# Products of ones on TensorE at the seams of a twelve-sublayer decoder

**Profile.** How to read it: one execution, slowest core, us unless ns; L and a number is a source line. 1 busy time by engine, 2 the same in 40 slices (tenths; PEclk the granted TensorE clock), 3 DMA queues, 4 the chain that set the end, 5 groups by cost and what they waited for, 6 DMA issues and landing times. The chain is left out here.

```text
span 5091.7 us, 63762 instructions
## 1 busy us (share of the span) xinstructions
PE 4342.9 (85%) x23432; PEld 2333.7 (46%) x23432; DVE 2631.3 (52%) x5937; ACT 1908.5 (37%) x3552; POOL 990.6 (19%) x1124
## 2 busy tenths in 40 slices
PE   6798889889679888988967988898896898889888
PEld 3454444643344444464344544446434454444643
DVE  6656343744655634364465563436446555343644
ACT  3243222536324322253632432226363243222636
POOL 2121110323212111032321211003232121100322
PEclk8898899989789899998978989999797898999989
DMA  2000100000100010000010001000001000100000
GB/s 81 1 3 28 59 6 0 3 18 1 57 1 3 28 59 6 0 3 18 2 56 1 3 28 59 6 0 3 18 3 55 1 3 28 59 6 3 1 18 5
DMA packets 20912, 93.11 MB, mean 18 GB/s; under 512 B 5228, under 2 KB 14444, under 8 KB 17796
## 3 DMA queue, kind: packets, MB, share of 16 engines
q1 hardware_dynamic: 20580, 88.80, 4.6%
HBM read 86.70 MB, written 2.10 MB: 17 GB/s over the span
## 5 line engine op out<-in xcount | busy, mean ns | idle before, releaser
L217 POOL TENSOR_SCALAR rstd_e<-mean_var 128x4 f32<-128x4 f32 x120 | 27.5, 229 | 2421.5 <-DVE mean_var L183 2421.0
L2199 DVE TENSOR_TENSOR arena<-ps,arena 128x512 f32<-128x512 f32 x256 | 176.5, 691 | 466.3 <-ACT arena L2149 466.3
L2149 ACT ACTIVATE arena<-ps 128x512 f32<-128x512 f32 x288 | 172.0, 597 | 605.6 <-PE ps L2097 605.5
L1644 ACT ACTIVATE arena<-ps 77x512 f32<-77x512 f32 x384 | 196.4, 591 | 417.7 <-PE ps L1562 417.7
L2096 PE MATMUL ps<-xT,w_even 128*128 128x512 f32 x576 | 307.7, 616 | 3.1 <-DVE arena L2186 3.1
L2551 PE MATMUL ps<-w_even,w_odd 128*128 128x512 f32 x640 | 303.4, 618 | 2.8 <-issue 2.8
L2103 PE MATMUL ps<-arena,w_even 128*128 128x512 f32 x576 | 294.9, 594 | 7.0 <-DVE arena L2199 4.8
L766 PE MATMUL ps<-xT,w_even 128*128 128x512 f32 (+1 forms) x544 | 269.5, 619 | 0.4
L2097 PE MATMUL ps<-arena,w_even 128*128 128x512 f32 x512 | 265.0, 599 | 0.0
L206 DVE TENSOR_TENSOR y_tok<-ps,x_tok 128x512 f32<-128x512 f32 x72 | 49.4, 686 | 344.5 <-PE ps L704 265.2
L1835 PE MATMUL ps<-arena,w_odd 128*128 128x512 f32 x512 | 220.4, 592 | 0.0
(11 more groups left out here) (441 smaller groups left out, 9353.7 us busy)
## 6 DMA issues: line engine op xcount, KB each, us to landing
w_even<-in_w SPq DMA_DIRECT2D x4, 6916.0 KB, 19.1
w_even<-in_w SPq DMA_DIRECT2D x4, 3313.5 KB, 10.8
w_odd<-in_w SPq DMA_DIRECT2D x4, 2824.5 KB, 9.7
w_odd<-in_w SPq DMA_DIRECT2D x4, 2095.0 KB, 8.5
w_odd<-in_w SPq DMA_DIRECT2D x4, 2048.0 KB, 15.1
x_in<-in_x SPq DMA_DIRECT2D x10, 256.0 KB, 2.9
w_odd<-in_w SPq DMA_DIRECT2D x4, 577.0 KB, 3.3
result<-x_tok SPq DMA_DIRECT2D x8, 256.0 KB, 2.3
```

The costliest lines, as they stand in the source:

```text
L1644: nc.scalar.activation(m["PT"][j % 2][:, c, :], bank(2 + c)[0:KC, :], ACT.Exp, scale=scale)\
L2149: nc.scalar.activation(e_sg[i % 2], bank(i % 2), ACT.Silu).then_inc(e_silu.sem, 1)
L2199: j = nc.vector.tensor_tensor(e_h[i % 2], bank(2 + i % 2), e_sg[i % 2], ALU.mult)
```

**Old kernel.**

- median of 3 runs: 5091.27 us (5081.23 to 5100.21)
- span of the profiled execution: 5091.7 us, beside that median of 5091.27 us
- TensorE products (PE): busy 4342.9 us, 85% of the span, 23432 instructions
- VectorE (DVE): busy 2631.3 us, 52%
- ScalarE (ACT): busy 1908.5 us, 37%
- GpSimd (POOL): busy 990.6 us, 19%
- mean granted TensorE clock: 0.902 of full speed

**Task.**

```python
def _layernorm(x, axis=-1, eps=1e-05):
    m = jnp.mean(x, axis=axis, keepdims=True)
    v = jnp.var(x, axis=axis, keepdims=True)
    return (x - m) / jnp.sqrt(v + eps)

# in reference(), weights left out of the calls here
x = _layernorm(x + _L0_attn_ref(x))           # linear attention, running sums over tokens
x = _layernorm(x + _L0_xattn_ref(ctx_1024, x))
x = _layernorm(x + _L0_ffn_ref(x))            # router, 32 experts
x = _layernorm(x + _L1_attn_ref(x))
x = _layernorm(x + _L1_xattn_ref(x, ctx_1024))
x = _layernorm(x + _L1_ffn_ref(x))            # gated, two hidden layers of 512
x = _layernorm(x + _L2_attn_ref(x))
x = _layernorm(x + _L2_xattn_ref(x, ctx_1024, ctx_1024, mask))
x = _layernorm(x + _L2_ffn_ref(x))            # router, 8 experts
x = _layernorm(x + _L3_attn_ref(x))
x = _layernorm(x + _L3_xattn_ref(x, ctx_1024, ctx_1024, mask))
x = _layernorm(x + _L3_ffn_ref(x))            # router, refinement
```

**Patch.**

`pe_hold(k, n)` issues n matmuls of a 128 x 128 block of ones (bfloat16) against 512 columns of ones, written to PSUM bank k; nothing reads what they write. It has no semaphore wait of its own. The diff puts such calls into TensorE's stream at some seams, in front of a wait in most places, with 2 to 36 products each; 184 products in a step over all places, and 736 in the four steps.

```diff
--- before.py
+++ after.py
@@ -166,6 +166,12 @@
                 mm = nc.tensor.transpose(ps[:, 6 + g, b * P:(b + 1) * P], src_of(key)[g][:, b, :], ident)
             mm.then_inc(xT_psum.sem, 1)
 
+        def pe_hold(k, n):
+
+            for _ in range(n):
+                nc.tensor.matmul(bank(k), ones_bf[:, :], ones_bf[:, :].rearrange("p (r k) -> p r k", r=1)
+                                 .to_broadcast([P, 4, P]), start=True, stop=True)
+
         def src_of(key):
             return x_in if key == "in" else y_tok if key in ("x1", "x2") else x_tok
 
@@ -273,6 +279,9 @@
                 mm.then_inc(a_cum.sem, 1)
 
             def project_heads(g):
+                if g:
+                    pe.wait_ge(a_mul.sem, a_mul[6])
+                    pe_hold(2, 22)
                 pe.wait_ge(a_on.sem, a_on[NB * g + NB - 1])
                 for b in range(NB):
                     mm = nc.tensor.transpose(ps[:, 6 + g, b * P:(b + 1) * P], a_o[g][:, b, :], ident)
@@ -509,8 +518,10 @@
                     hidden(0)
                 if i == 16:
                     down(0)
+            pe_hold(0, 18)
             pe_turn_state(pe, "x2", 1)
             hidden(1)
+            pe_hold(0, 9)
             pe_l0f_route(pe, 0)
             down(1)
             nc.tensor.drain().then_inc(layer_done.sem, 1)
@@ -1622,11 +1633,15 @@
                     if i == 7:
                         pe_project_heads(pe, L, 0)
                 if L == L1X:
+                    pe_hold(1, 9)
                     pe_turn_state(pe, L1X, 0)
                     pe_l1f_gate_up(pe, 0)
                     pe_l1f_gate_up(pe, 1)
                 if L == L2X:
+                    pe_hold(1, 8)
                     pe_l2f_route(pe, 0)
+                if L == L3X:
+                    pe_hold(1, 4)
                 pe_project_heads(pe, L, 1)
                 nc.tensor.drain().then_inc(layer_done.sem, 1)
             return run
@@ -1821,6 +1836,8 @@
                 if i >= 2:
                     if c == 0:
                         pe_turn_state(pe, L1X, g)
+                    if i == 2:
+                        pe_hold(4, 10)
                     pe_l1f_gate_up(pe, i)
             for s, (w, src) in enumerate((("h1", g_h), ("h2", g_y))):
                 for i, (g, c) in enumerate(GC):
@@ -1918,6 +1935,7 @@
         def pe_l2a(pe):
             pe.wait_ge(*w_loaded(L2A))
             for g in G:
+                pe_hold(5, 4 if g else 12)
                 pe_turn_state(pe, L1F, g)
                 pe.wait_ge(xT_ready.sem, xT_ready[L1F, g])
                 nc.tensor.matmul(bank(3 * g), W(L2A, "Wq"), xT[g][:, :], start=True, stop=True).then_inc(d_pr.sem, 1)
@@ -1925,6 +1943,7 @@
                     mm = nc.tensor.matmul(ps[:, 3 * g + 1 + b // 2, (b % 2) * 256:(b % 2) * 256 + 256],
                                           xT[g][:, b * P:(b + 1) * P], W(L2A, "Wkv"), start=True, stop=True)
                 mm.then_inc(d_pr.sem, 1)
+            pe_hold(7, 10)
             for g in G:
                 pe.wait_ge(d_feat.sem, d_feat[g])
                 for b in range(NB):
@@ -2102,7 +2121,9 @@
                 w = W(L2F, "w2")[:, n * P:(n + 1) * P] if n < 32 else W(L2F, "w2s")[:, (n - 32) * P:(n - 31) * P]
                 nc.tensor.matmul(bank(6 + g), w, e_h[i % 2], start=(n == 0), stop=(n == 35)).then_inc(e_down.sem, 1)
 
+            pe_hold(2, 10)
             turn_weights(0)
+            pe_hold(2, 2)
             spread(0, 0)
             for i, (g, n) in enumerate(EC):
                 gate_up(i)
@@ -2233,6 +2254,8 @@
         def pe_l3a(pe):
             pe.wait_ge(*w_loaded(L3A))
             for g in G:
+                if g:
+                    pe_hold(0, 4)
                 pe_turn_state(pe, L2F, g)
                 pe.wait_ge(xT_ready.sem, xT_ready[L2F, g])
                 nc.tensor.matmul(bank(6 + g), W(L3A, "Wq"), xT[g][:, :], start=True, stop=True).then_inc(c_qp.sem, 1)
@@ -2290,6 +2313,7 @@
                     pe.wait_ge(c_exp.sem, c_exp[L3A, 15])
                     pe_context_part(pe, L3X, "k")
                 if i == 17:
+                    pe_hold(2, 15)
                     pe_context_queries(pe, L3X, 0)
                     pe_context_part(pe, L3X, "v")
             pe_project_heads(pe, L3A, 1)
@@ -2511,6 +2535,8 @@
                     .then_inc(i_staged.sem, 1)
 
             def spread(g):
+                if g == 0:
+                    pe_hold(2, 5)
                 pe.wait_ge(i_sel.sem, i_sel[g])
                 for k in range(3):
                     o = free(("turned", g, k))[0:24, 0:T // 2].bitcast(BF16)
@@ -2558,12 +2584,16 @@
                 for k in range(2):
                     nc.tensor.matmul(free(("refine", g, k)), W(L3F, "fw1")[:, k * P:(k + 1) * P], xT[g][:, :],
                                      start=True, stop=True).then_inc(i_staged.sem, 1)
+                if g:
+                    pe_hold(0, 3)
                 pe.wait_ge(i_taken.sem, i_taken["refine", g, 1])
                 o = free(("refine", g, 2))
                 for k in range(2):
                     mm = nc.tensor.matmul(o, W(L3F, "fw2")[:, k * P:(k + 1) * P], i_h[g][k], start=(k == 0),
                                           stop=(k == 1))
                 mm.then_inc(i_staged.sem, 1)
+                if g:
+                    pe_hold(0, 3)
                 pe.wait_ge(i_taken.sem, i_taken["refine", g, 2])
                 for b in range(NB):
                     mm = nc.tensor.transpose(ps[:, 6 + g, b * P:(b + 1) * P], i_res[g][:, b * P:(b + 1) * P], ident)
@@ -2608,6 +2638,7 @@
             pe.wait_ge(sub_read.sem, sub_read[L3F, 0])
             refine(1)
             nc.tensor.drain().then_inc(layer_done.sem, 1)
+            pe_hold(0, 36)
 
         def act_l3f(act):
             def take(item, out, rows=P, f=ACT.Copy, **kw):
```

**Outcome.** The kernel needs nearly the same time, 0.27% less.

| | before | with the change |
|---|---|---|
| median of 10 runs | 5087.85 us (5080.65 to 5100.21) | 5075.56 us (5061.66 to 5080.06) |
| span of the profiled execution | 5091.7 us | 5060.0 us |
| mean granted TensorE clock | 0.902 | 0.924 |
| PE busy | 4342.9 us | 4471.5 us |

The ratio of the change to before is 0.9973, with a 95% interval of 0.9962 to 0.9983: about 14 us faster by the ratio (the two medians are 12 us apart), where 80 us were forecast. The profiled run is the fastest of its ten (5061.66 us), so the differences read from its trace are larger than the typical ones.

What follows compares the result with a forecast made beforehand. It took the seams as bound by TensorE's waits on other engines and the slow clock behind them. 30 us a step, 120 us in all, less 30% and a few us for overruns, gave about 80 us: 5010 us, range 4930 to 5080.

Steps and rivals of the forecast that it cites:

- The bound at the seams and the behaviour of the clock: At seams TensorE waits for VectorE, GpSimd and ScalarE, then its products run at the lower clock level for a while.
- The cost of the holds: Added products take about 0.22 us each at full clock; most holds end before what they precede is released.
- The gain at four seams: At four seams, full clock would give back half of about 40 us slow busy time: 20 us a step.
- The other held seams: Held seams beyond the four, estimated at half as much again, making 30 us a step, 120 us in all.
- 30% off the sum: Taken off the 120 us for a last idle piece, clock falls in some places, and earlier waits on VectorE or ScalarE.
- The way to a slower kernel: Holds start at low clock, 0.43 us a product, and overrun the release: about 5155 us; slower by over 0.5%: 0.08.

**Why the prediction was wrong.**

The forecast was 5010 us, 80 us or 1.6% less than before, and most likely faster by over 0.5%. Measured were 5075.56 us, by the ratio 14 us or 0.27% less: inside the range of 4930 to 5080 us, at its upper end, with a sixth of the gain.

The main cause of the small gain: a slow stretch of TensorE that a hold takes away at one seam is largely paid back by slow stretches elsewhere, because the holds (the added products of ones) change the moment at which later work meets the changes of the clock. In the profiled run the shortened parts give 18.6 us a step and the lengthened ones take 10.4 us back, 6.4 us of them in the end of layer 1's self-attention and its cross-attention: 78.2 us before, 84.6 us with the change, at the same busy times of the other engines. No hold stands there but 9 products at its very end, and 6.0 of the 6.4 us are lost ahead of them. Between the holds of layer 0 and this stretch lie 70.1 us at full clock throughout, in both kernels, so what reaches it from those holds is, as far as the traces show, the moment of arrival alone. That this moment decides was shown by adding useless products in that part, where TensorE never pauses. Eight of them in the kernel before, with no hold at a seam, made that stretch 83.1 us and the kernel 0.42% slower; eight in the changed kernel made it 77.3 us, and the kernel 0.67% faster than before instead of 0.27%; sixteen made it 87.2 us and left 0.07% (0.9993, interval 0.9983 to 1.0002). Over all steps traced the stretch took 76.6 to 80.1 us where the clock first fell 18.9 to 19.5 us behind its start (except for two of these 18 steps, at 83.1 and 86.6 us), and 79.7 to 96.5 us where it first fell after 17.3 to 18.4 us.

How much of the loss belongs to the change and how much to the one execution traced is less sure: in the first step of three kernels that run the same products up to there, the stretch took 77.4, 83.1 and 89.1 us.

Point by point:

- *The bound at the seams and the behaviour of the clock* (TensorE waits for the other engines, then runs at the lower level for a while) was right: at the start of layer 1's feed-forward the holds raised the clock from 0.82 to 1.00 (second step) and the stretch fell from 29.8 to 24.9 us.
- *The cost of the holds* was right in kind. At full clock 36 products took 7.94 us, 0.22 us each. Two holds began at the low clock and ran past the release: 9 products took 3.6 us where the wait had been 3.0 us, 8 took 3.4 us where it had been 2.5 us. Both were repaid by the faster work behind them (4.5 and 1.8 us). The hold of 15 stood ahead of a turn that had not waited and pushed it back by 3.2 us; the wait behind it shrank from 5.1 to 1.8 us.
- *The gain at four seams, 20 us a step as half of the slow busy time*, was the first step that failed. Measured: 0.4 us less behind the step's seam and 0.85 us more in its pause, 1.6 us less at the seam to layer 0's feed-forward, 4.5 us at that of layer 1, 1.8 us at that of layer 2, together 7 to 8 us. Half of the slow busy time is won only if nobody but TensorE is waited for. At the start of layer 2's feed-forward the path goes through the router on VectorE. The stretch from the turn of the state to the first expert product, before and then changed (length; busy us of PE, its weight load, VectorE, ScalarE, GpSimd; clock; DMA):

```profile
1955.80:1967.28 11.48, 6.07 (x25) 4.59 (x26) 6.25 (x37) 2.70 (x4) 0.45 (x2) 0.50 0.16 53
```

```profile
1942.59:1952.89 10.30, 6.49 (x38) 3.73 (x36) 6.18 (x37) 2.69 (x4) 0.39 (x2) 0.98 0.18 59
```

The clock went from 0.50 to 0.98 and the stretch lost 1.2 us of 11.5. The first and the last instruction of the router's chain on VectorE, before

```profile
1959.48 0.19 DVE L2157 TENSOR_REDUCE arena<-ps 128x4 f32<-128x32 f32 x1 [3.83 <-PE ps L2062]
...
1964.38 0.18 DVE L698 CAST arena<-arena 128x32 bf16<-128x32 f32 x1
```

and with the change

```profile
1945.16 0.19 DVE L2178 TENSOR_REDUCE arena<-ps 128x4 f32<-128x32 f32 x1 [3.08 <-PE ps L2081]
...
1950.05 0.18 DVE L709 CAST arena<-arena 128x32 bf16<-128x32 f32 x1
```

are 4.90 and 4.89 us apart: that part doesn't know of TensorE's clock.
- *The other held seams, 10 us a step, and 30% off the sum* left some 20 us a step, and the shortened parts did give 18.6 us. That this agrees is luck in part: the four seams gave less than half of their 20 us, the others about the 10 us put in for them, and the 30% taken off for other reasons (a last idle piece, waits on VectorE or ScalarE) happens to cover the first miss.
- *Nothing was put in for parts without a hold.* This is the step that cost the prediction most. The 30% were taken off among other things because the clock may fall all the same in some places; that whole stretches without a hold would become slower than before was in no term of the sum. The lengthened parts take 10.4 us a step in the profiled run, more than half of the gain; some 9.3 us of it are such stretches (6.0 and 3.3 us), the rest the overrun of one hold and the step's end.
- *The way to a slower kernel*, holds that overrun, was real but small. The danger lay where no hold was.

How little the slow time tells of the time: in the profiled runs it fell from 998 to 768 us and the span by 32 us. With the holds at the start of layer 1's feed-forward alone the kernel was as fast as with all of them (ratio 0.9972 against 0.9973), with 19 products in place of 184 in a step. Without the first layer's holds and those at the step's end the kernel did at least as well (0.9935; medians 5069.31 against 5075.56 us, in different series of runs).

What stays open: the changed kernel's timed median is 14 us above its profiled run. The stretch in layer 1 may have taken other lengths in other runs, as it took 77 to 96 us over the steps of the six trial kernels, but only one run of the changed kernel has a trace. With holds lengthened to nearly fill their waits the kernel took 0.9935 of the time before, and its trace, taken in the slowest of its four runs, has no place that accounts for the difference to the change. The second loss, 3.3 us a step in the cross-attention of layer 3 with the clock down from 0.95 to 0.87, was not tested by itself.

**What to carry to other kernels.**

Filling waits with useless products pays at a seam where large products of TensorE's own follow the wait and nothing else is on the path (one such seam gave the 14 us here); try such seams one by one, beginning with the one that has the most product work right behind it. A change of a few microseconds anywhere ahead of a stretch in which TensorE is only partly busy can cost or give 10% of that stretch by its clock alone, so read the granted clock of the parts that the change doesn't touch before crediting it with a gain or loss. Before adding more, delay the work by a few added products in a saturated part: if the time moves by more than the delay, the measured difference is partly a matter of where the work lands.

**What the runs showed of the hardware.**

Only two clock levels occur in the traces, 1.0 and 0.50 of 2.4 GHz. After 5.6 us without a product the clock was low in spite of 36 products at full clock before the pause, and the first eight products of the step took 1.97 us behind it, as they did without the hold behind a pause of 12.55 us. The same instructions on the same data took from 76.6 to 96.5 us with a clock between 0.89 and 0.63 according to when they started against the clock's changes, and the order is not one of more or less delay: 0, 1.7 and 3.5 us added to the changed kernel gave 84.6, 77.3 and 87.2 us. The Trainium skill, page "TensorE: Matmul & The Clock Gate", section "What's actually happening", says that the slow level is the default and that activity releases it, and that the same kernel meets a different number of slow products according to how its start falls against the timing of the block that watches TensorE's activity. The traces agree on both: the first eight products of the program took 1.94 us, the pace of 1.2 GHz, and in the eight kernels, which run the same products at their start, the clock first rose 11.8 to 13.2 us behind the first of them. Two kernels that differ by eight products a step, worth 7 us, were 0.6% of 5 ms apart (0.9933 against 0.9993). The same page, section "Wait — 56ns, not 53.3ns?", gives 215.7 ns from one product of 512 columns to the next at full clock; the 36 products of the hold start 216.0 ns apart and agree with it.
